# Attention loop of a ViT block: softmax one tile further ahead, no unread matmuls, gate steps through PSUM

**Profile.** How to read it: one execution, slowest core, us unless ns; L and a number is a source line. 1 busy time by engine, 2 the same in 40 slices (tenths; PEclk the granted TensorE clock), 3 DMA queues, 4 the chain that set the end, 5 groups by cost and what they waited for, 6 DMA issues and landing times.

```text
span 191.5 us, 3549 instructions
## 1 busy us (share of the span) xinstructions
PE 165.5 (86%) x1020; PEld 134.6 (70%) x1020; DVE 108.5 (57%) x370; ACT 86.8 (45%) x218; POOL 87.0 (45%) x70
## 2 busy tenths in 40 slices
PE   2599999979999829998999997799999999999730
PEld 2489665657878719985644344799999999999620
DVE  0056666589767993556464993455565555566300
ACT  3000189375676603623016701566555666666300
POOL 3013345466899850658988700033333333333430
PEclk9999999999999965597555599999999999999996
DMA  5999999999999998221899203213443333322222
GB/s 161 283 314 251 274 280 284 269 271 270 158 172 141 177 185 253 71 61 26 240 287 244 50 9 72 47 29 49 59 62 64 59 60 51 53 21 26 21 26 21
DMA packets 25160, 26.09 MB, mean 136 GB/s; under 512 B 4718, under 2 KB 21468, under 8 KB 25140
## 3 DMA queue, kind: packets, MB, share of 16 engines
q1 hardware_dynamic: 21364, 23.23, 51.2%
q0 software_dynamic: 3776, 2.61, 10.1%
HBM read 22.99 MB, written 7.25 MB: 158 GB/s over the span
## 4 chain that ended last, share of the span: by engine, by line
PE 34%; issue 22%; DMA 20%; DVE 8%; ACT 7%; POOLq 2%; SPq 2%; POOL 1%
DMA out_y<-y,tokblk 13%; PE bank L533 7%; PE bank L498 5%; DMA x_sb<-in_patches 3%; PE bank L623 3%; PE bank L520 3%; PE bank L634 3%; DMA dispatched<-pay,rowu 3%; DVE pay L1158 2%; PE bank L632 2%; POOLq L476 2%; PE bank L607 2%; PE bank L576 2%; PE bank L526 1%; POOL out_y L481 1%
## 5 line engine op out<-in xcount | busy, mean ns | idle before, releaser
L481 POOL DMA_INDIRECT out_y<-y,tokblk x14 | 21.9, 1566 | 54.9 <-DVE y L1273 54.9
L533 PE MATMUL bank<-rest_pack 111*128 111x512 bf16 x91 | 31.1, 469 | 5.3 <-ACT h L888 5.2
L758 PE MATMUL bank<-we,hthi 128*128 x84 | 25.9, 370 | 1.4 <-DVE htlo L1264 1.4
L760 PE MATMUL bank<-we,htlo 128*128 x84 | 21.1, 251 | 0.0
L533 PEld LDWEIGHTS bank<-rest_pack 111*128 111x128 bf16 x91 | 9.5, 115 | 15.5 <-ACT h L888 5.9
L734 PE MATMUL bank<-we,xahi 128*128 x56 | 20.0, 358 | 0.3 <-DVE xb L1245 0.3
L397 POOL TENSOR_TENSOR rstd<-veps,nhalf 111x1 f32<-111x1 f32 (+1 forms) x12 | 7.0, 582 | 29.3 <-DVE veps L1001 29.3
L498 PE MATMUL bank<-wtok_sb,x_sb 128*111 128x192 f32 (+1 forms) x72 | 14.6, 365 | 6.1 <-DMA wtok_sb<-in_w_tok 5.7
L430 POOL DMA_INDIRECT dispatched<-pay,rowu x12 | 17.5, 1462 | 3.6 <-issue 3.0
L949 ACT ACTIVATE hid<-bank 128x384 f32<-128x384 f32 x28 | 13.8, 492 | 9.8 <-PE bank L734 9.8
L498 PEld LDWEIGHTS bank<-wtok_sb,x_sb 128*111 128x111 f32 (+1 forms) x72 | 12.4, 186 | 7.9 <-DMA wtok_sb<-in_w_tok 6.2
(11 more groups left out here) (142 smaller groups left out, 377.9 us busy)
## 6 DMA issues: line engine op xcount, KB each, us to landing
raw<-in_w SPq DMA_DIRECT2D x8, 576.0 KB, 11.7
raw<-in_w_a SPq DMA_DIRECT2D x8, 384.0 KB, 7.9
raw<-in_w_bb SPq DMA_DIRECT2D x8, 384.0 KB, 6.6
dispatched<-in_pad_rows SPq DMA_DIRECT2D x1, 2131.5 KB, 26.3
dispatched<-in_pad_rows SPq DMA_DIRECT2D x1, 2030.0 KB, 31.6
x_sb<-in_patches SPq DMA_DIRECT2D x5, 333.0 KB, 7.9
raw<-in_w_b SPq DMA_DIRECT2D x8, 192.0 KB, 5.9
xin<-dispatched SPq DMA_DIRECT2D x14, 101.5 KB, 2.2
```

The source lines that it names most:

```text
L481: pool.indirect_dma_start(out, bass.IndirectOffsetOnAxis(ap=tokblk[:, b:b + 1], axis=0), y[:, b % 2, :], None, compute_op=ALU.add).then_in ...
L533: mm(bank[bk][:, 0:4 * 128], identh_sb[0:TOK, :], onesh_sb[:, :].unsqueeze(1).to_broadcast([TOK, 4, 128]), start=True, stop=True)
L758: mm(o[:, 0:2 * D], hthi[:, f, :], w, start=(f == 0), stop=False)
L760: mm(o[:, 0:D], htlo[:, f, :], w, start=False, stop=False)
```

**Old kernel.**

| what | value |
|---|---|
| median of 3 runs | 194.08 us (193.78 to 196.76) |
| the profiled execution's time / its span | 193.32 us / 191.5 us |
| busy share of the span: PE, DVE, POOL, ACT | 86%, 57%, 45%, 45% |
| first embedding matmul; 60 of 72 in one run | 3.69 us; 10.58 to 20.72 us |
| first values matmul (L607) of tiles 1, 2, 3 | 48.03, 55.88, 63.70 us |
| one unread matmul (L533) in that stretch | 0.38 us |
| half-clock tile after 70 us: its first unread matmul; the next scores | 70.54; 81.29 us |
| one split of a weight on GpSimd (L405, L411, L413) | 2.63, 1.80, 1.80 us |
| last matmul of the last ranks; last scatter landed | 104.2; 113.05 us |
| weights of experts 6 and 7 issued | from about 90 to 95 us |
| first expert block starts | about 117 us |

**Task.**

```python
h = L0_tok(x)                                   # patches (768) @ W + b, then the class token in front
h = h + attention(layernorm(h))                 # Q, K with rope, causal softmax, @ W_o
xf = layernorm(h).reshape(-1, 192)
gates = softmax(xf @ Wg + bg)
topk_g, topk_i = top_k(gates, 2)
y = gelu(xf @ W1[e] + b1[e]) @ W2[e] + b2[e]    # per expert e, hidden width 768
out = h + sum of the two chosen y, each times its gate
```

**Change tried.** Scores, maximum and exponentials of a tile are issued one tile further ahead, with two buffers of probabilities. The unread matmuls in the loop go (those before tile 0 are kept and grow), and those of the tail become fewer; ten unread matmuls are put before the first transfer lands. The first weights and patches come in two transfers instead of six. In `rows`, the reciprocal of the gates' sum and the selected row numbers are written to PSUM, the ranks get their own columns or banks, and the row numbers are reduced straight to integers. The order on every engine follows; expert 5's split of `W1` goes from GpSimd to VectorE, ScalarE rounds a weight ahead of the copy of the attended rows, GpSimd takes a tile's root after both splits, the last bias rows come after the last dispatch, and the tail interleaves the last gates with the last attention tile.

```diff
...
 EARLY = 6
-LG, IO, RK = 2 * TOK, 2 * TOK + E, 2 * TOK
+LG, IO, RK = 2 * TOK, 2 * TOK + E, 4 * TOK
 PC = LD + 1
-FILL_PROBS, FILL_VALUES, FILL_ATTENDED, FILL_TABLE, FILL_LANDED, FILL_FIRST = 1, 1, 2, 20, 7, 5
-WPARTS = 3
+FILL_PROBS, FILL_VALUES, FILL_TABLE, FILL_LANDED, FILL_FIRST = 6, 3, 20, 7, 5
+WARM = 10
...
         after_spent = keep.at
+        warm = hn2t[0:HALF, 1, 1, 0:64].bitcast(BF16)
...
         ks = second("ks", [HALF, 2, 2, TOK])
-        probs = second("probs", [TOK, QUADS, TOK])
+        probs = second("probs", [TOK, 2, QUADS, TOK])
         ld_x = [sem(f"ld_x{t}") for t in range(TILES)]
-        ld_w = [sem(f"ld_w{c}") for c in range(WPARTS)]
+        ld_w = sem("ld_w")
+        warm_set = sem("warm_set")
...
+        def ranks_bank(t):
+            return bank[(0, 0, 0, 2, 1, 6)[t]]
+
...
-            for c in range(WPARTS):
-                ks = slice(c * KC // WPARTS, (c + 1) * KC // WPARTS)
-                sp.dma_start(x_sb[:, 0, ks, :], patches[0][:, ks, :]).then_inc(ld_w[c], 16)
-                sp.dma_start(wtok_sb[:, ks, :], w_tok[:, ks, :]).then_inc(ld_w[c], 16)
+            sp.dma_start(wtok_sb[:, :, :], w_tok).then_inc(ld_w, 16)
+            sp.dma_start(x_sb[:, 0], patches[0]).then_inc(ld_x[0], 16)
...
-            def dispatch(t):
+            def dispatch(t, choices=(0, 1)):
                     pool.wait_ge(padded, 32)
-                for j in range(2):
+                for j in choices:
-            for s in range(2):
-                pool.dma_start(out[N + s * BLK:N + s * BLK + BLK, :], pad_rows[:, s, C_X:PAY]).then_inc(added[s], 16)
                 root(t, 0)
+            for s in range(2):
+                pool.dma_start(out[N + s * BLK:N + s * BLK + BLK, :], pad_rows[:, s, C_X:PAY]).then_inc(added[s], 16)
...
             bias_rows(0, EARLY)
-            for t in range(TILES):
-                if t < 3:
-                    split_w1(t + 1)
-                    root(t, 1)
-                    split_w2(t + 1)
-                if t == 3:
-                    split_w1(4)
-                if t == 4:
-                    split_w2(4)
-                if t == 5:
-                    split_w1(5)
-                if t >= 3:
-                    root(t, 1)
-                    dispatch(t - 3)
-            bias_rows(EARLY, E)
+            for t in range(3):
+                split_w1(t + 1)
+                split_w2(t + 1)
+                root(t, 1)
+            split_w1(4)
+            root(3, 1)
+            dispatch(0)
+            split_w2(4)
+            root(4, 1)
+            dispatch(1)
+            dispatch(2)
+            root(5, 1)
                 dispatch(t)
+            bias_rows(EARLY, E)
...
+            pe.wait_ge(warm_set, 1)
+            for _ in range(WARM):
+                mm(bank[6][:, 0:4 * 128], warm[:, :], warm[:, :].unsqueeze(1).to_broadcast([HALF, 4, 128]), start=True,
+                   stop=True)
+            pe.wait_ge(ld_w, 16)
                 n = ROWS[t]
-                if t >= 1:
-                    pe.wait_ge(ld_x[t], 16)
+                pe.wait_ge(ld_x[t], 16)
                 for k in range(KC):
-                    if t == 0 and k * WPARTS % KC == 0:
-                        pe.wait_ge(ld_w[k * WPARTS // KC], 32)
...
                     pe.wait_ge(ks_ready, t)
-                if t >= 5:
-                    pe.wait_ge(row_ready, t - 4)
...
                     pe.wait_ge(less_ready, t)
+                if t >= 5:
+                    pe.wait_ge(row_ready, t - 4)
...
                     pe.wait_ge(v_ready, TILES - 1)
-                fill(2, 4 if t == 0 else FILL_PROBS)
+                if t == 0:
+                    fill(2, FILL_PROBS)
                 for q in range(QUADS):
-                    last = tr(bank[2][0:n, TOK * q:TOK * q + TOK], probs[:, q, 0:n], ident_sb[0:TOK, 0:TOK])
+                    last = tr(bank[2][0:n, TOK * q:TOK * q + TOK], probs[:, t % 2, q, 0:n], ident_sb[0:TOK, 0:TOK])
...
                     pe.wait_ge(am_ready, 2 * t)
-                fill(3, FILL_VALUES)
+                if t == 0:
+                    fill(3, FILL_VALUES)
...
                     pe.wait_ge(rope_ready, TILES)
-                fill(7, FILL_ATTENDED)
...
                 pe.wait_ge(chosen_ready, t + 1)
-                pe.wait_ge(ks_ready, min(TILES, t + 5))
-                if t >= 1:
-                    pe.wait_ge(row_ready, t)
-                o = bank[1][0:n, RK:RK + E]
+                if t < 3:
+                    pe.wait_ge(less_ready, min(TILES, t + 5))
+                    if t >= 1:
+                        pe.wait_ge(row_ready, t)
+                else:
+                    pe.wait_ge((pt_copied, ks_ready, qs_ready)[t - 3], TILES)
+                o = ranks_bank(t)[0:n, RK:RK + E]
...
             fill(0, 3)
             qk_t(0)
             project(TILES - 1)
-            for i in range(TILES + 1):
-                if i < TILES:
-                    scores(i)
+            scores(0)
+            qk_t(1)
+            for i in range(TILES):
+                probs_t(i)
+                if i + 1 < TILES:
+                    scores(i + 1)
                 if i >= 1:
                     attended_t(i - 1)
-                if i >= 2:
-                    gates_t(i - 2)
-                if i + 1 < TILES:
-                    qk_t(i + 1)
+                values(i)
+                if i >= 3:
+                    ranks(i - 3)
                 if i >= 1:
                     out_project(i - 1)
                 if i >= 2:
-                    if i == TILES:
-                        fill(0, 3)
+                    gates_t(i - 2)
+                if i + 2 < TILES:
+                    qk_t(i + 2)
+                if i >= 2:
                     logits(i - 2)
-                if i < TILES:
-                    probs_t(i)
-                if i >= 3:
-                    ranks(i - 3)
-                if i < TILES:
-                    values(i)
-            fill(0, 4)
+            attended_t(TILES - 1)
+            gates_t(TILES - 2)
+            ranks(TILES - 3)
+            out_project(TILES - 1)
+            logits(TILES - 2)
+            fill(3, 2)
             ranks(TILES - 2)
-            fill(0, 4)
+            fill(3, 3)
             gates_t(TILES - 1)
-            fill(0, 2)
+            fill(3, 1)
             logits(TILES - 1)
-            fill(0, 4)
+            fill(3, 2)
             ranks(TILES - 1)
+            pe.wait_ge(less_ready, TILES)
+            pe.wait_ge(row_ready, 3)
             for t in range(TILES):
                 for j in range(2):
                     last = mm(bank[0][:, 0:E], onesh_sb[0:ROWS[t], :], chosen[0:ROWS[t], t, j, :],
...
             fill(3, FILL_FIRST)
-            pe.wait_ge(lo_dve, 7)
-            pe.wait_ge(lo_pool, 9)
+            pe.wait_ge(lo_dve, 8)
+            pe.wait_ge(lo_pool, 8)
...
                 act.wait_ge(less_ready, t + 1)
-                fn(probs[:, :, 0:n], probs[:, :, 0:n], ACT.Exp).then_inc(p_ready, 1)
+                fn(probs[:, t % 2, :, 0:n], probs[:, t % 2, :, 0:n], ACT.Exp).then_inc(p_ready, 1)
...
                 act.wait_ge(aot_done, t + 1)
+                if t == 0:
+                    act.wait_ge(b1_lo, 1)
...
             copy_k(0)
             v_parts(TILES - 1)
-            for i in range(TILES + 2):
+            exps(0)
+            copy_k(1)
+            for i in range(TILES):
+                turned(i)
+                if i >= 3:
+                    gate_exp(i - 3)
                 if i >= 2:
                     copy_h(i - 2)
-                if 1 <= i <= TILES:
+                if i + 1 < EARLY:
+                    round_w1(i + 1)
+                if i >= 1:
                     copy_attended(i - 1)
+                if i + 1 < TILES:
+                    exps(i + 1)
+                if i + 1 < EARLY:
+                    round_w2(i + 1)
                 if i >= 2:
                     copy_second(i - 2)
-                if i < TILES:
-                    exps(i)
-                if i + 1 < TILES:
-                    copy_k(i + 1)
-                if i < TILES:
-                    turned(i)
-                if i >= 2:
-                    gate_exp(i - 2)
-                if i + 1 < EARLY:
-                    round_w1(i + 1)
-                    round_w2(i + 1)
+                if i + 2 < TILES:
+                    copy_k(i + 2)
+            gate_exp(TILES - 3)
+            copy_h(TILES - 2)
+            copy_attended(TILES - 1)
+            copy_second(TILES - 2)
+            gate_exp(TILES - 2)
+            copy_h(TILES - 1)
+            copy_second(TILES - 1)
+            gate_exp(TILES - 1)
             for e in range(EARLY, E):
                 round_w2(e)
                 round_w1(e)
...
+            v.memset(warm, 1.0).then_inc(warm_set, 1)
...
                 dve.wait_ge(s_done, t + 1)
-                if t >= 1:
-                    dve.wait_ge(pt_done, t)
+                if t >= 2:
+                    dve.wait_ge(pt_done, t - 1)
```

(62 more changed lines are left out.)

**Estimate beforehand.** Bound to 104 us by one chain per tile through TensorE, VectorE and ScalarE, then by the untouched expert blocks. Savings of 16 us less 6 us lost gave 10 us, 194 to 184 us; predicted 184.5 us, 177 to 191.

**Effect.** Change in run time: +4.5%.

The changed kernel takes 202.94 us in the median of 10 runs (201.01 to 205.33), the kernel before 193.95 us in 10 runs beside it. The ratio is 1.0451 with a 95% interval of 1.0399 to 1.0503: slower by 4.5%, where 184.5 us was forecast. Some executions of either kernel are one or two per cent longer at a lower granted clock; the ratio compares those without it, and the profiled execution after is one of the long ones (span 203.6 us), with its first expert blocks at half clock, so its times are used up to those blocks.

What follows compares the result with a forecast made beforehand.

Steps and rivals of the forecast that it cites:

- 1 us less at the start: First transfers: loading them whole saves four issues, about 1 us.
- 5 in the loop: Attention loop: four fewer unread matmuls and no wait for exponentials save 1 us for each of five tiles, 5 us.
- 6 for a stall: Gate product of 4.28 us beside GpSimd's splits: short with a PSUM operand; stall and half-clock aftermath return 6 us.
- 5 more for expert 5's weights: Attention loop: ScalarE meets expert 5's rounding before a copy TensorE needs; weights landing near 76 us cost some 5 us.
- The tail: After the attention loop: fewer unread matmuls and an earlier last gate return about 4 us.
- the last weights: After the dispatch: late weights of experts 6 and 7 keep another 1 us or so.
- the clock: TensorE in the attention loop: half clock follows the gate product's 4.24 us idle; unread matmuls cost about 0.4 us each.
- the rival that the prediction named: Without unread matmuls, half clock from the first tile, 3 us more per tile: 199 us; slower by over 2%: 0.08.

**Why the prediction was wrong.**

The forecast was 184.5 us (177 to 191); the kernel took 202.9 us, 4.5% more than before. By the forecast's own terms (1 us less at the start, 5 in the loop, 6 for a stall, against 5 more for expert 5's weights) the attention loop was to end 7 us earlier. Its last output projection ended 11.5 us later, at 103.8 us instead of 92.3. The tail gave 4.4 us back and the last weights took 1.3 us, so the first expert matmul started 8.5 us later, at 126.8 us.

**The main cause: a large weight split on VectorE waited for GpSimd.** In the reordered loop VectorE issues a split of expert 0 (the remainder of a rounded weight, 128x1152) while GpSimd runs three weight splits back to back. It took 6.91 us instead of 1.34, and TensorE idled 5.30 us behind it. With this split and a smaller one (64x768, 3.58 us instead of 0.94) moved behind the loop, the kernel took 197.3 us instead of 202.9, and the first expert matmul started 6.1 us earlier. With the split of the bias b2 moved too, it took 195.6 us, 1.3% over the kernel before instead of 4.5%, and that matmul started 7.7 us earlier, of the 8.5 us lost. The traces of this last kernel and the changed one part in a single tile: the values matmuls of tile 2 (tiles counted from 0) start at 55.28 against 56.07 us, those of tile 3 at 62.94 against 70.38 us, and from there both take 10.5 us a tile at half clock. The smaller hold is not shown to cost anything: TensorE was busy behind it, and a hold of 2.3 to 3.6 us stayed at that place in every variant of the changed kernel. The runs used several chips, so the comparison across them rests on the ratios and on these starts.

The Trainium skill states a sharing that bears on this in "GPSIMD Engine Reference", section "Specifications": GpSimd shares its SBUF interfaces with VectorE, with contention for VectorE instructions that have two SBUF inputs or use a two-port mode. This trace agrees, with 6.91 us for a split of two SBUF inputs that otherwise takes 1.34.

**The step that failed.** The prediction saw this hold in the kernel before, a gate product of two elements that took 4.28 us, and counted 6 us for its removal. The product did become short (0.16 us, with one operand in PSUM). But the prediction took the hold for a property of that instruction. The runs show it passing from one instruction to the next, at a place where GpSimd runs its splits: there the 64x768 split took 3.58 us, with it moved b2's split 2.99 us (0.40 otherwise), with that moved a copy of six elements 2.33 us (0.17 otherwise), each ending within a microsecond after GpSimd's run. The new order put two large ones there, and the prediction did not read the new VectorE order against GpSimd's. The test from the other side, GpSimd's splits moved and VectorE's left, was not made.

**A second step failed: the clock.** The prediction counted the unread matmuls (matmuls whose results nobody reads) as a cost to be saved, and half clock as something that only the stall brings. In the changed kernel the clock fell at 47 us, ahead of the large hold, after TensorE had waited 1.31 us for an ordinary VectorE step; it came back at 53.5 us and fell again at about 61 us for the rest of the loop. Without the large hold it fell at about 62 us all the same, with TensorE 8.70 of 9 us busy, and a tile then took 10.5 us instead of 6.9. As far as the traces show, the forecast gain went there even without the hold. Half clock from the first tile, for want of unread matmuls, was the rival that the prediction named, at 199 us; it was half right. Putting the old number back in the changed kernel did not help (206.0 us). Taking them out of the old loop cost no time (193.5 us) and no clock up to its stall, but the clock then stayed down where it had come back at 82 us. In the tighter loop, with these splits and expert 5's moved late, twice the old number kept full clock to 84 us, for 8.1 us a tile instead of 6.9, more than the 7.8 us of the kernel before. No variant beat the kernel before beyond its uncertainty. What makes the clock fall stays open: the loop with b2's split still in it kept its clock until it stopped at 71 us, and the one without, 0.6 us earlier in time, lost it at 62 us.

**Right on its own: the loop at full clock.** One microsecond less per tile was forecast. With the two splits moved, two tiles took 6.9 us each instead of 7.8 while the clock stayed full. In the changed kernel itself tiles ran at half clock from 64 us on, 10.5 us each, so nothing of it was left.

**The wait for expert 5's weights** (forecast about 5 us) did not occur in the changed kernel, whose loop was too late for it. It was real: with the two splits of expert 0 moved, the weights landed at 76.1 us and TensorE idled 6.7 us.

**Start, tail and last weights were sized right.** The whole first transfers brought the end of the embedding from 20.72 to 19.77 us (1 us forecast). From the end of the last output projection to the last ranks took 11.9 us before (92.3 to 104.2) and 7.5 us after (103.8 to 111.3), 4 us forecast. The weights of experts 6 and 7, given about 1 us, now set the end: the attention buffers came free 12.6 us later than before (102.5 against 89.8 us), expert 7's weights landed at 119.8 us, and the last split was done at 125.6 us. But from the last row numbers to the first expert matmul it took 14.8 us (112.0 to 126.8) against 13.5 us before (104.8 to 118.3), only 1.3 us more.

**What to carry to other kernels.**

When an order changes, lay the new program of VectorE against GpSimd's long stretches, not only against its semaphores: a large split or copy from SBUF to SBUF belongs in a gap in which GpSimd waits, as the 1.34 us split in the kernel before did. Moving one held instruction can hand the hold to the next one of its kind, so check who inherits it, and whether TensorE waits for it at all. A loop that is tightened may need more unread matmuls than the loose one did, and the price of a tile must then be taken with them.

**What the runs showed of the hardware that was not expected.**

- The hold does not depend on size: as the larger instructions were moved away, a copy of six elements per partition took 2.33 us in the same place (0.17 us otherwise). It does not meet every instruction. VectorE's instructions with an input in PSUM kept their time beside GpSimd's splits (the 0.62 us subtraction of the maximum at 54.99 us in the kernel with expert 5's rounding and splits late too, GpSimd busy throughout), and so did small ones from SBUF to SBUF: in the kernel before, a step of the statistics took 0.18 us and a reduction at 68.08 us 0.17 us, each beside a running split.

```profile
53.33 1.80 POOL L413 TENSOR_TENSOR we<-raw,we 64x768 fp32r<-64x768 f32 x1
...
54.45 0.18 DVE L1000 BATCH_NORM_AGGREGATE mv<-stats 111x2 f32<-111x6 f32 x1
```

- The hold can outlast several of GpSimd's instructions: the 128x1152 split got through only behind all three. It need not: in the kernel before, the gate product ended at 67.98 us, behind the second of three splits (67.95 us), while the third ran on to 69.71 us.
- TensorE's clock can fall to 1.2 GHz without a long wait: with b2's split late it was 8.70 us busy of 9 and waited at most 0.24 us at a time from 54 to 62 us, and then ran at 0.50. At half clock it stayed there in the changed kernel while TensorE was busy 9.74 of 10 us with small fp32 matmuls. It came back in the run of 39 dense unread matmuls after the tail (0.84 from 114 to 118 us).
- An execution whose first expert blocks start at half clock pays 3.2 to 3.6 us over the expert phase (76.4 to 76.8 us against 73.2).
